# A Strassen GNN layer with its output store moved from SyncE to ScalarE, and one remainder, the gathers and the window placement reordered

## The edit

- The store of a finished group goes from SyncE's queue, where it came three groups later in program order, to ScalarE's, straight behind the last normalisation of that group and ahead of `seed_y` of the next group.
- The remainder of B22 is computed ahead of those of T1 and T2 instead of behind them; TensorE's own wait for it ahead of M3 goes, since the waits for T1 and T2 now count it.
- GpSimd starts the gathers of all further windows of both sides ahead of the remainders of T3 and T4; side 1's came behind them.
- VectorE places all further windows of side 0 ahead of the sums of C12 and C22; from the second on they came behind them.

```diff
@@ -33,7 +33,7 @@
 BLOCKS = 4
 A_OF = {M1: 0, M2: 1, M3: 2, M4: 3, M5: 4, M6: 5, M7: 6}
 B11, B21, B22, T4, T1, T2, T3 = range(7)
-LO11, LO21, LO_T1, LO_T2, LO22 = range(1, 6)
+LO11, LO21, LO22, LO_T1, LO_T2 = range(1, 6)
 HI11, HI21, HI22, HI_T1, HI_T2, HI_T3, HI_T4 = range(1, 8)
 
 
@@ -354,14 +354,6 @@
                              x[bass.ds(g * TILES * P, r * n), :].rearrange("(j p) d -> p j d", p=r)
                              ).then_inc(x_loaded, 16)
 
-            def store(g, shape):
-                r, n = shape
-                if not isinstance(g, int) or g:
-                    sp.wait_ge(stored, g * 16)
-                sp.wait_ge(normed, g * TILES + n)
-                sp.dma_start(out[bass.ds(g * TILES * P, r * n), :].rearrange("(j p) d -> p j d", p=r),
-                             rows[0:r, bass.ds((g % RING) * TILES, n), :]).then_inc(stored, 16)
-
             def load_xT(s, g):
                 if not isinstance(g, int) or g:
                     sp.wait_ge(xT_loaded[s], 16 * g)
@@ -399,8 +391,6 @@
                 load_xT(0, g)
                 n = load_windows(g)
                 load_xT(1, g)
-                if not isinstance(g, int) or g > RING:
-                    store(g - 1 - RING, FULL)
                 load_x(g - 1, FULL)
                 load_rest(g, n)
 
@@ -413,11 +403,7 @@
             load_group(2)
             with sp.Fori(3, groups) as g:
                 load_group(g)
-            store(groups - 1 - RING, FULL)
             load_x(groups - 1, LAST)
-            store(groups - 2, FULL)
-            store(groups - 1, LAST)
-            sp.wait_ge(stored, 16 * groups)
 
 
         @block.gpsimd
@@ -491,8 +477,9 @@
                 for s in range(UNITS):
                     gather(sides[s].base, g)
 
-            def gather_more(s, g, n):
-                first_further(pool, s, g, n, gather)
+            def gather_more(g, n):
+                for s in range(UNITS):
+                    first_further(pool, s, g, n, gather)
 
             def gather_rest(g, n):
                 for s in range(UNITS):
@@ -520,23 +507,20 @@
                     norm_factors(g - 2, FULL)
                 gather_base(g + 1)
                 last_sums(g)
-                gather_more(0, g + 1, n)
+                gather_more(g + 1, n)
                 last_remainders(g)
-                gather_more(1, g + 1, n)
 
             gather_base(0)
             pool.wait_ge(table_ready, 2)
             n = further_windows(pool, 0)
-            for s in range(UNITS):
-                gather_more(s, 0, n)
+            gather_more(0, n)
             gather_rest(0, n)
             pool.wait_ge(table_ready, 3)
             n = further_windows(pool, 1)
             gather_base(1)
             last_sums(0)
-            gather_more(0, 1, n)
+            gather_more(1, n)
             last_remainders(0)
-            gather_more(1, 1, n)
             round_(1, factors=False)
             with pool.Fori(2, groups - 1) as g:
                 round_(g)
@@ -654,6 +638,14 @@
                         nc.scalar.activation(y, y, ACT.Identity, bias=shift[0:r, j:j + 1],
                                              scale=inv_std[0:r, j:j + 1]).then_inc(normed, 1)
 
+            def store(g, shape):
+                r, n = shape
+                act.wait_ge(normed, g * TILES + n)
+                if not isinstance(g, int) or g:
+                    act.wait_ge(stored, g * 16)
+                act.dma_start(out[bass.ds(g * TILES * P, r * n), :].rearrange("(j p) d -> p j d", p=r),
+                              rows[0:r, bass.ds((g % RING) * TILES, n), :]).then_inc(stored, 16)
+
             def first_further_windows(s, g, n):
                 first_further(act, s, g, n, split_hi)
 
@@ -694,6 +686,7 @@
                     drain_second(g + 1)
                 if not first_group:
                     normalise(g - 1, FULL, (2, 3))
+                    store(g - 1, FULL)
 
             for t in range(2):
                 seed_g2(0, t)
@@ -715,6 +708,8 @@
             act.wait_ge(table_ready, 3)
             for_groups(act, body)
             normalise(groups - 1, LAST, range(TILES))
+            store(groups - 1, LAST)
+            act.wait_ge(stored, 16 * groups)
 
 
         @block.vector
@@ -864,13 +859,13 @@
                 dve.wait_ge(op_hi_ready, 7 * g + HI22)
                 wait_alone(dve, diff_ready, 2 * g + 1)
                 nc.vector.tensor_tensor(t2, ps_hT[1][:, :], t1, ALU.subtract).then_inc(diff_ready, 1)
+                nc.vector.tensor_tensor(op_lo[:, B22], ps_hT[1][:, :], op_hi[:, B22].bitcast(F32),
+                                        ALU.subtract).then_inc(op_lo_ready, 1)
                 wait_alone(dve, diff_ready, 2 * g + 2)
                 for b, t, hi in ((T1, t1, HI_T1), (T2, t2, HI_T2)):
                     dve.wait_ge(op_hi_ready, 7 * g + hi)
                     nc.vector.tensor_tensor(op_lo[:, b], t, op_hi[:, b].bitcast(F32),
                                             ALU.subtract).then_inc(op_lo_ready, 1)
-                nc.vector.tensor_tensor(op_lo[:, B22], ps_hT[1][:, :], op_hi[:, B22].bitcast(F32),
-                                        ALU.subtract).then_inc(op_lo_ready, 1)
 
             def hidden(g, block_):
                 dve.wait_ge(hid_hi_ready, BLOCKS * g + block_)
@@ -935,13 +930,9 @@
                     n = further_windows(dve, g + 1)
                 hidden(g, C11)
                 if then:
-                    place(0, g + 1)(sides[0].base, g + 1)
-                    with dve.If(n[0] > 0):
-                        place(0, g + 1)(sides[0].more[0], uses_so_far(dve, 0, 0, g + 1), 1)
+                    first_windows(0, g + 1, n)
                 sum_c12(g)
                 sum_c22(g)
-                if then:
-                    first_further(dve, 0, g + 1, n, place(0, g + 1), 1)
                 if not first_group:
                     residual(g - 1, FULL, 3)
                 hidden(g, C12)
@@ -1099,7 +1090,6 @@
                 if not first_group:
                     second_product(g - 1, FULL, 3, (0, 1))
                 pe.wait_ge(z_seeded, g + 1)
-                pe.wait_ge(op_lo_ready, 5 * g + LO22)
                 strassen(g, M3, Z, False)
                 pe.wait_ge(t3_lo_ready, g + 1)
                 strassen(g, M7, Y, False)
```

## What the kernel has to compute

```python
x = normal((50000, 512))                       # float32
src = randint((25000,), 0, 50000)
dst = 50000 * uniform((25000,)) ** 2.0         # then both sorted by dst

agg = segment_sum(x[src], dst, num_segments=50000)
h = x + agg
h = relu(h @ W1 + b1)
h = relu(h @ W2 + b2)
y = x + h
out = (y - mean(y)) / sqrt(var(y) + 1e-5)      # over the 512 features
```

## Where the time went without the edit

| | |
|---|---|
| median of 3 runs | 2464.61 us (2463.13 to 2465.66) |
| the profiled execution | 2465.66 us, span 2463.9 us, mean granted clock 0.991 |
| PE busy | 2361.8 us, 96% of the span |
| PEld (weight loads, beside the matmuls) | 2123.8 us, 86% |
| DVE (VectorE) busy | 2059.7 us, 84% |
| ACT (ScalarE) busy | 1777.6 us, 72% |
| POOL (GpSimd) busy | 1106.4 us, 45% |
| chain that ended last, by engine | PE 63%, DVE 19%, issue 9%, ACT 3%, DVEq 3% |

### One profiled run, no edit

The page is one execution under the profiler, slowest core; times in us unless marked ns, Lnnn a source line. Parts: engine busy times, 40 slices in busy tenths (PEclk is TensorE's granted clock), DMA queues, the critical chain, the costliest instruction groups (busy, mean ns, idle before and its releaser), DMA issues.

```text
span 2463.9 us, 65174 instructions
## 1 busy us (share of the span) xinstructions
PE 2361.8 (96%) x15279; PEld 2123.8 (86%) x15280; DVE 2059.7 (84%) x3645; ACT 1777.6 (72%) x3333; POOL 1106.4 (45%) x1386
## 2 busy tenths in 40 slices
PE   4799999999999999999999999999999999999997
PEld 3788888888888888889888888888888888889886
DVE  5688888888888888888888888888888888888886
ACT  3467677777777777777777777777777777777775
POOL 5455455454544444444444444444444444444443
PEclk8999999999999999999999999999999999999999
DMA  5445445455454445445445445445445445445442
GB/s 149 129 149 169 167 153 177 147 171 170 153 174 146 161 154 170 149 151 177 151 151 175 150 150 177 148 152 177 147 153 175 148 154 174 147 156 174 147 156 104
DMA packets 200957, 386.87 MB, mean 157 GB/s; under 512 B 56232, under 2 KB 56232, under 8 KB 200896
## 3 DMA queue, kind: packets, MB, share of 16 engines
q1 hardware_dynamic: 177424, 310.39, 36.0%
q0 software_dynamic: 22960, 74.96, 10.5%
q10 hardware_dynamic: 528, 1.05, 0.1%
HBM read 284.23 MB, written 102.83 MB: 157 GB/s over the span
## 4 chain that ended last, share of the span: by engine, by line
PE 63%; DVE 19%; issue 9%; ACT 3%; DVEq 3%; DMA 1%; ACTq 1%; SPq 0%; POOL 0%; POOLq 0%
PE ps_g L1018 30%; PE ps_c L1018 26%; PE ps_hT L1018 8%; DVE op_lo L870 7%; DVE raw L866 2%; DVE raw L863 2%; DVE rows L907 2%; DVEq L278 1%; ACTq L287 1%; ACT op_hi L601 1%; DVE ps_c L892 1%; DVE op_lo L872 1%; ACT ps_c L628 1%; ACT hid_hi L627 1%; DVE ps_c L898 1%
## 5 line engine op out<-in xcount | busy, mean ns | idle before, releaser
L1018 PE MATMUL ps_c<-op_hi,w_hi 128*128 128x256 f32 x2744 | 775.8, 283 | 30.0 <-DVE op_lo L870 16.5
L1018 PE MATMUL ps_c<-op_lo,w_hi 128*128 128x256 f32 x2744 | 765.0, 279 | 0.0
L1018 PE MATMUL ps_c<-op_hi,w_lo 128*128 128x256 f32 x2744 | 764.6, 279 | 0.0
L1018 PE MATMUL ps_g<-w_hi,hid_hi 128*128 128x512 f32 x1564 | 614.8, 393 | 1.5 <-DVE hid_lo L877 1.5
L1018 PE MATMUL ps_g<-w_hi,hid_lo 128*128 128x512 f32 x1564 | 615.0, 393 | 0.0
L1018 PE MATMUL ps_g<-w_lo,hid_hi 128*128 128x512 f32 x1564 | 612.1, 391 | 0.0
L1018 PEld LDWEIGHTS ps_c<-op_hi,w_hi 128*128 128x128 f32 x2744 | 517.1, 188 | 73.8 <-DVE op_lo L870 29.5
L1018 PEld LDWEIGHTS ps_c<-op_lo,w_hi 128*128 128x128 f32 x2744 | 516.3, 188 | 8.4
L1018 PEld LDWEIGHTS ps_c<-op_hi,w_lo 128*128 128x128 f32 x2744 | 517.9, 189 | 0.0
L639 ACT ACTIVATE hid_hi<-ps_c 128x512 fp32r<-128x512 f32 x294 | 165.3, 597 | 331.0 <-PE ps_g L1018 289.3
L482 POOL TENSOR_TENSOR inv_std<-var_eps,minus_half 128x4 f32<-128x4 f32 x98 | 102.3, 1044 | 633.9 <-DVE var_eps L926 633.9
(11 more groups left out here) (102 smaller groups left out, 3614.3 us busy)
## 6 DMA issues: line engine op xcount, KB each, us to landing
xT_in<-in_xT SPq DMA_DIRECT2D x196, 512.0 KB, 4.9
rows<-in_x SPq DMA_DIRECT2D x97, 1024.0 KB, 5.3
out<-rows SPq DMA_DIRECT2D x97, 1024.0 KB, 4.3
side_base_rec<-by_dst SPq DMA_DIRECT2D x196, 1.0 KB, 2.2
side_base_gath<-in_x,side_base_rec POOLq DMA_INDIRECT x196, 3.7
side_more_rec<-by_dst SPq DMA_DIRECT2D x91, 1.0 KB, 2.5
side_more_gath<-in_x,side_more_rec POOLq DMA_INDIRECT x91, 4.6
rows<-in_W SPq DMA_DIRECT2D x1, 1024.0 KB, 6.2
```

What stands on the lines that cost most here:

```text
L1018: return nc.tensor.matmul(out_, a, b, start=start, stop=stop, skip_group_check=True)
```

## Measured

The kernel now needs 3.1% more time.

The changed kernel takes 2539.92 us (median of 4 runs, 2538.27 to 2541.92) against 2463.87 us of the kernel before (4 runs): a ratio of 1.0309, with a 95% interval of 1.0291 to 1.0327, or 76 us more. The profiled execution took 2537.0 us, with a span of 2535.2 us and a mean granted clock of 0.986.

A forecast was written before the change was run, and what follows sets the result against it. It took TensorE as busy nearly throughout late groups, waiting only ahead of M5 for T1's remainder. 2464.6 + 24 (store) - 8 (C22's sum) gave about 2480 us, settled at 2477, 8 times in 10 between 2455 and 2504.

The forecast's parts named there:

- What bounds the kernel there: Late groups: TensorE busy nearly throughout, idle once per group ahead of M5, 0.22 us per group of about 23.2 us.
- The store's cost: On ScalarE before the seed of bank Y: M2 loses about 0.25 us per group, plus 24 us over 98 groups.
- The early groups: Early gathers on GpSimd and windows placed together on VectorE touch only early groups with further windows: given nothing.
- B22 ahead of T1: On VectorE: fills time in which T1 stood still, M5 unchanged; most of C22's 10.1 us wait goes, minus 8 us.
- M3's wait: On TensorE: taking the wait away changes nothing, as B22 is ready long before.

## Looking back

### Why the prediction was wrong

The forecast was 2477 us, slower, within 2455 to 2504; the kernel took 2539.92 us. The direction was right and the size was far off. The main cause of the measured loss is the store's place on ScalarE: with the store alone put back on SyncE the changed kernel took 2485.85 us, so 54 of the 76 us hang on it. The other 22 us come from the two reorderings of gathers and window placement, in the first five groups. Against a sum of 2480 us that is 30 us more for the store, 22 us for reorderings that were put at nothing, and 8 us that were to be gained and were not: 2540 us. Not run was the kernel before with the store alone moved.

- **What bounds the kernel there: right.** The prediction saw TensorE busy but for one wait per group ahead of M5, and a slack of 0.66 us for ScalarE's seed of bank Y, which M2 needs. Both are in the trace. Measured in the kernel after, M2 starts 0.64 us late, and a group takes 23.69 us against 23.13 us late in the run.

- **The store's cost: the right mechanism, and the term mis-sized.** This is the step that failed. The prediction added 0.1 us for the wait, 0.44 us of issue and 0.3 us of addresses, which is 0.84 us, and made M2 0.25 us late (0.84 less 0.66 is 0.18): 24 us over 98 groups. The 0.1 and the 0.3 us rested on no row. The wait and the addresses took 0.24 us together and the issue 0.39 us, less than foreseen. Left out was the 0.54 us from the end of the issue to the seed, the loop's branch and the next group's waits. In the kernel before ScalarE had no idle time there; on the reading given here its sequencer got through them while the engine was still normalising. Behind a wait for the engine's own last result they lie open, and ScalarE stood still for 1.18 us. Less the slack that is 0.52 us; the seed had started 0.07 us before the normalisation's end, and M2 starts 0.05 us behind the seed's, which makes the 0.64 us. With that wait alone in the store's place and the store on SyncE, ScalarE stood still for 0.52 us and the kernel took 2485.00 us, no more than without the wait. So the 54 us come from the whole sum overrunning the slack, and not from one of its parts.

- **The queue and the traffic: no part of it.** With the store kept on ScalarE's queue but issued behind the next group's seeds of bank Y and of the transposed rows, the kernel took 2490.19 us; 50 of the 54 us were back. From SyncE's queue and from ScalarE's the store landed in a median of 4.3 us. The Trainium skill, page "DMA: Bandwidth & Descriptors", section "Issuing engines are not separate DMA queues", says that the transfers run on the same 16 engines whoever starts them, and that only the sequencer's time to initiate one is at stake. The trace agrees, with 0.39 us per issue; the place of an issue then decides whether that time is hidden.

- **The early groups: wrong, a term put at nothing.** The prediction gave the reordered gathers and window placement nothing, since they touch only groups with further windows. With the gathers' order alone changed the kernel took 2477.53 us (13.7 us more), and with the placement alone 2474.71 us (10.9 us more). In the first group GpSimd now starts seven further gathers in a row instead of four, 1.0 to 1.3 us each, and only then makes T3's remainder, which M7 needs: TensorE waited up to 5.2 us for it, 2.3 us before. VectorE places side 0's windows ahead of C22's sum, which M4 needs: up to 3.0 us, 1.3 us before.

- **The clock adds to that.** TensorE stood idle for 5.21 us ahead of M7 in the first group of the kernel after, and for 2.28 us in the kernel before. These are two stretches behind that pause in each kernel, the kernel before and then the kernel after (stretch and length, busy time with counts for PE, PEld, DVE, ACT and POOL, granted clock, DMA share, GB/s):

```profile
96.00:99.00 3.00, 2.49 (x12) 2.20 (x11) 2.96 (x6) 1.25 (x3) 2.54 (x3) 0.50 0.21 51
99.00:102.00 3.00, 2.71 (x23) 2.72 (x24) 2.70 (x9) 1.86 (x5) 2.39 (x3) 0.98 0.68 182
```

```profile
99.00:102.00 3.00, 1.74 (x8) 1.74 (x9) 2.96 (x3) 0.00 (x0) 2.84 (x3) 0.50 0.45 142
102.00:105.00 3.00, 2.21 (x10) 1.91 (x10) 3.00 (x6) 1.19 (x2) 0.73 (x1) 0.50 0.30 87
```

  In both kernels the granted clock fell to 0.50, 1.2 GHz instead of 2.4 GHz. In the kernel before it was back after about one product, in the kernel after it held for two. The second of them, 12 matmuls, took 2.93 us, against 1.39 us in the late groups:

```profile
103.98 2.93 PE ps_c L1009 x12
```

  What the clock is worth can be estimated from TensorE's busy time up to the fifth group, the kernel before and then the kernel after (columns as above):

```profile
0.00:253.37 253.37, 197.09 (x1277) 178.67 (x1279) 184.14 (x376) 137.26 (x250) 127.92 (x136) 0.93 0.50 152
0.00:275.27 275.27, 206.83 (x1267) 186.81 (x1269) 195.99 (x376) 137.48 (x250) 127.84 (x135) 0.88 0.46 140
```

  Of the 21.9 us that the kernel after is behind there, 9.7 us are a longer busy time for the same matmuls, and 12.2 us are idleness. By this estimate a little under half of the early loss is the lower clock.

- **B22 ahead of T1: right that it is free, wrong that it gives.** The prediction had T1's remainder held up by GpSimd's subtraction, and B22 filling that time. Alone, the move made 2464.40 us against 2464.0 us, and M5's wait was 0.23 us, as without it (0.22 us). The 8 us that it was to give back by an earlier sum of C22 did not come: that wait was 10.5 us with it, 10.1 us without. Much of the time that VectorE gained went into a longer wait for ScalarE's part of C11, which comes in VectorE's order ahead of C22's sum (without the move and with it):

```profile
DVE hid_lo L877 <- ACT ps_c L628: 73.5, 98, 2.1
```

```profile
DVE hid_lo L877 <- ACT ps_c L628: 111.1, 97, 2.3
```

  The Trainium skill, page "SBUF — State Buffer", section "Who interferes with whom", says that a VectorE instruction with two SBUF inputs shuts out, or is shut out by, a GpSimd instruction that reads SBUF, and that one with at most one SBUF input, outside the two-port modes, is not affected. The trace agrees: B22's remainder, with one input in PSUM, took 0.68 us, partly beside GpSimd's subtraction. T1's and T2's, with both in SBUF, took 3.21 us for two, where the shortest one of the run took 0.68 us.

- **M3's wait: right.** Its removal is part of the run with B22 moved alone, which shows no difference.

### What to carry to other kernels

A DMA issued from a compute engine costs little where the engine has queued work to run on, and much where it waits for that engine's own last result ahead of something on the critical path: price the whole serial run from the awaited result to the next instruction (waits, addresses, issue, loop branch), and compare that with the slack. Here the same store cost 54 us in one place, and 4 us behind the next group's seeds, where its issue began half a microsecond later. A reordering that touches only the first few groups should still be priced there by the longest case, with the pause that it gives TensorE: here five groups cost 22 us.

### What the runs showed of the hardware

ScalarE's sequencer reads ahead far enough to hide a loop's branch and the next waits: there was no idle time between two groups without a wait for its own result, 0.52 us with such a wait, and 1.18 us with a store behind it, whose issue took 0.39 us. GpSimd's subtraction of two 128x512 tiles in SBUF makes a VectorE subtraction with two SBUF inputs stand still (3.51 us for two in the kernel before, where the shortest one took 0.69 us) and leaves one with a PSUM input alone (0.68 us). TensorE's granted clock fell from 1.00 to 0.50 behind pauses of 2.28 and 5.21 us in the first group.
